# Feed-forward attention in units of one image on row and column tiles of the matmul array, and one power instruction for two expert tiles

### What is the reference?

```python
# B = 64 images, S = 65 tokens, D = 128, NH = 8 heads, dh = 16
def _L0_ffn_ref(x, Wq, bq, Wk, bk, Wv, bv, Wo, bo, g1, beta1, g2, beta2, Wg, bg, W1, b1, W2, b2):
    q = (x @ Wq + bq).reshape(B, S, NH, dh)
    k = (x @ Wk + bk).reshape(B, S, NH, dh)
    v = (x @ Wv + bv).reshape(B, S, NH, dh)
    scores = jnp.einsum('bqhd,bkhd->bhqk', q, k) / jnp.sqrt(jnp.float32(dh)).astype(x.dtype)
    attn = jax.nn.softmax(scores, axis=-1)
    ctx = jnp.einsum('bhqk,bkhd->bqhd', attn, v).reshape(B, S, D)
    sa = ctx @ Wo + bo
    x = _layernorm(x + sa, g1, beta1)
    t = x.reshape(-1, D)
    idx = jnp.argmax(t @ Wg + bg, axis=-1)
    ...            # h, y: the two matmuls of each expert, Gelu between; only expert idx counts
    return _layernorm(x + moe, g2, beta2)
```

### What was edited?

A unit becomes one whole image, eight heads, and is worked in two slots. The copy of the keys out of PSUM is now made four times by ScalarE, each with a per-row scale that keeps two of the heads, and the scores of an image are two matmuls on 64 rows each, into the two banks of `ps_h`. VectorE takes maxima, differences, sums and reciprocals of 8 heads at once; GpSimd multiplies the exponentials by the reciprocals. The transposes of the weights go back into the same columns of `ps_h` that held scores, so they wait until the next image's scores have been read. The contexts come out transposed, as 32-row column tiles into free columns of the first bank; this removes the transposes of the contexts. The scores of an image wait until the contexts of the image two before have been copied. The rank matmuls of F4 move from slot 3 to slot 5, and into `ps_a1`. In the expert stage one GpSimd power serves two tiles. Further lines, not shown, rename semaphores, move buffers and keep three groups instead of four in `x_ring`.

```diff
@@ -518,6 +516,10 @@
             pool.wait_ge(s_pads, 16 * (E + 4))
 
             def body(k, j, q):
+                if q % 2 == 0 and tile(k, 3):
+                    t, a = k - 3, q // 2
+                    upto(pool, s_mc, 3, t)
+                    nc.gpsimd.tensor_tensor(rs_m[:, 2 * a:2 * a + 2], ve_m[:, 2 * a:2 * a + 2], mhalf[:, 0:2], ALU.pow).then_inc(s_mr, 1)
...
-                if tile(k, 3):
-                    t, a = k - 3, (q + 1) % 2
-                    upto(pool, s_mc, 3, t)
-                    nc.gpsimd.tensor_tensor(rs_m[:, a:a + 1], ve_m[:, a:a + 1], mhalf[:, 0:1], ALU.pow).then_inc(s_mr, 1)
...
@@ -800,26 +798,16 @@
                 upto(pool, s_chain, 3, g)
                 nc.gpsimd.tensor_tensor(rs[0:S, :], ve[0:S, :], mhalf[0:S, :], ALU.pow).then_inc(s_r, 1)
 
-            def masked_k(g, u, p):
-
-                b, hf = u // 2, u % 2
-                upto(pool, s_s2p, UNITS, g, u - 1)
-                kv = kT[:, p, b * S:(b + 1) * S].unsqueeze(1).broadcast_to([D, UH, S])
-                mv = head_mask[:, hf * UH:(hf + 1) * UH].unsqueeze(2).broadcast_to([D, UH, S])
-                nc.gpsimd.tensor_tensor(km[:, u % 2, :, :], kv, mv, ALU.mult).then_inc(s_km, 1)
+            def attention_weights(g, b):
+
+                e = e2[:, b % 2, :, :].rearrange("p a n -> p (a n)").rearrange("p (h n) -> p h n", h=H)
+                upto(pool, s_er, GI, g, b + 1)
+                nc.gpsimd.tensor_tensor(e, e, sm2[:, b % 2, :].unsqueeze(2).broadcast_to([S, H, S]), ALU.mult).then_inc(s_en, 1)
 
...
-                masks(2, 3)
                 if A1:
                     rstd("a1", s_a1c, s_a1r, g1)
-                masks(4)
+                if F2:
+                    attention_weights(f2, 0)
+                    attention_weights(f2, 1)
                 if F3:
                     rstd("f3", s_f3c, s_f3r, f3)
...
@@ -844,9 +831,13 @@
                         pool.wait_ge(s_scat[p], 16 * GI * ((f3 - 2) // 2 + 1 if isinstance(f3, int) else j - 3))
                     nc.gpsimd.tensor_tensor(ts[:, p, :, 0:D], xr[:, :, :], beta1_bc[:, :].unsqueeze(1).broadcast_to([S, GI, D]),
                                             ALU.add).then_inc(s_t, 1)
-                masks(6, 7)
+                if F2:
+                    attention_weights(f2, 2)
                 if A1:
                     weights(g1, 0)
+                    weights(g1, 1)
+                if F2:
+                    attention_weights(f2, 3)
                 if F4:
                     upto(pool, s_t, 1, f4)
                     upto(pool, s_id, 1, f4)
...
-            def scores(g, u, pq):
-                b = u // 2
-                upto(pe, s_km, UNITS, g, u + 1)
-                if u == 0:
+            def scores(g, b, pq):
+
+                if b == 0:
                     upto(pe, s_q, 1, g)
-                upto(pe, s_s2, UNITS, g, u)
-                nc.tensor.matmul(ps_s[0:S, 0:UW], qT[:, pq, b * S:(b + 1) * S],
-                                 km[:, u % 2, :, :].rearrange("p h s -> p (h s)"), start=True, stop=True)\
-                    .then_inc(s_s2p, 1)
-
-            def exp_transposes(g, u):
-                upto(pe, s_e2, UNITS, g, u + 1)
-                upto(pe, s_eT, UNITS, g, u)
-                upto(pe, s_cx, UNITS, g, u)
-                for h in range(UH):
-                    mm = nc.tensor.transpose(ps_e[0:S, h * S:(h + 1) * S], e2[:, u % 2, h * S:(h + 1) * S], ident[0:S, 0:S])
+                    upto(pe, s_k, HR, g)
+                upto(pe, s_s2, GI, g, b)
+                upto(pe, s_eT, GI, g, b - 1)
+                upto(pe, s_cT, GI, g, b - 1)
+                cols = slice(b * S, (b + 1) * S)
+                for t in range(2):
+                    rows = slice(64 * t, 64 * t + 64)
+                    mm = nc.tensor.matmul(ps_h[0:S, t * 512:t * 512 + SW].rearrange("p (r n) -> p r n", r=HR), qT[rows, pq, cols],
+                                          kT[rows, pq, :, cols], start=True, stop=True)
+                mm.then_inc(s_s2p, 1)
+
+            def weight_transposes(g, b):
+
+                upto(pe, s_en, GI, g, b + 1)
+                upto(pe, s_cT, GI, g, b)
+                upto(pe, s_s2, GI, g, b + 2 if b < GI - 1 or g < G - 1 else GI)
+                for h in range(H):
+                    c0 = (h // 4) * 512 + (h % 4) * S
+                    mm = nc.tensor.transpose(ps_h[0:S, c0:c0 + S], e2[:, b % 2, h // 4, (h % 4) * S:(h % 4 + 1) * S], ident[0:S, 0:S])
                 mm.then_inc(s_eTp, 1)
 
-            def contexts(g, u, pq):
-                b, hf = u // 2, u % 2
-                upto(pe, s_eT, UNITS, g, u + 1)
-                if u == 0:
+            def contexts(g, b, pq):
+
+                upto(pe, s_eT, GI, g, b + 1)
+                if b == 0:
                     upto(pe, s_v2, 1, g)
-                c0 = 300 + (u % 2) * UH * VW
-                for h in range(UH):
-                    hd = hf * UH + h
-                    mm = nc.tensor.matmul(ps_e[0:S, c0 + h * VW:c0 + (h + 1) * VW], eT[:, u % 2, h * S:(h + 1) * S],
-                                          va[:, pq, b, hd * VW:(hd + 1) * VW], start=True, stop=True)
+                for r in range(HT):
+                    for t in range(4):
+                        h = HT * t + r
+                        mm = nc.tensor.matmul(ps_h[32 * t:32 * t + 32, CX0:CX0 + S],
+                                              va[:, pq, b * 4 + t, 2 * r:2 * r + 2, :].rearrange("p r n -> p (r n)"),
+                                              eT[:, h // 4, (h % 4) * S:(h % 4 + 1) * S], start=(r == 0), stop=(r == HT - 1))
                 mm.then_inc(s_cp, 1)
...
-                    gc_, uc, pc, C_ = (f3, 7, p, F3) if slot == 0 else (f2, slot - 1, 1 - p, F2)
-                    if F2:
-                        if slot == 5 and F4:
-                            upto(pe, s_base, 1, f4)
-                        scores(f2, slot, 1 - p)
+                    gc_, bc, pc, C_ = (f3, GI - 1, p, F3) if slot < 2 else (f2, slot // 2 - 1, 1 - p, F2)
+                    if F2 and slot % 2 == 0:
+                        scores(f2, slot // 2, 1 - p)
...
-                        upto(pe, s_cT, 1, f3)
+                        upto(pe, s_cT, GI, f3)
+                        if F1:
+                            upto(pe, s_xaT, 1, f1)
+                        else:
+                            upto(pe, s_gt, 1, f3 - 1)
...
-                    if C_:
-                        exp_transposes(gc_, uc)
+                    if C_ and slot % 2 == 0:
+                        weight_transposes(gc_, bc)
...
-                        if F3:
-                            upto(pe, s_cx, UNITS, f3)
-                            if F1:
-                                upto(pe, s_xaT, 1, f1)
-                            else:
-                                upto(pe, s_gt, 1, f3 - 1)
-                            for b in range(GI):
-                                mm = nc.tensor.transpose(ps_f[:, b * S:(b + 1) * S], cx[:, p, b, :], ident[0:S, 0:S])
-                            mm.then_inc(s_cTp, 1)
...
-                    if C_:
-                        contexts(gc_, uc, pc)
-                    if F4 and slot == 3:
+                    if C_ and slot % 2 == 1:
+                        contexts(gc_, bc, pc)
+                    if F4 and slot == 5:
                         upto(pe, s_oh, 1, f4)
-                        if F2:
-                            upto(pe, s_s2, UNITS, f2, slot + 1)
+                        if A1:
+                            upto(pe, s_sub1, 2, g1)
                         upto(pe, s_base, 1, f4 - 1)
                         upto(pe, s_pos, 1, f4 - 1)
-                        c0, c1 = RANK0, RANK0 + GI * E
-                        nc.tensor.matmul(ps_s[0:S, c0:c1], triu[:, :], ohb[:, :, :].rearrange("p b e -> p (b e)"),
+                        c0, c1 = 0, GI * E
+                        nc.tensor.matmul(ps_a1[0:S, c0:c1], triu[:, :], ohb[:, :, :].rearrange("p b e -> p (b e)"),
                                          start=True, stop=False)
                         for sh in range(1, GI):
-                            nc.tensor.matmul(ps_s[0:S, c0 + sh * E:c1], ones[0:S, 0:S],
+                            nc.tensor.matmul(ps_a1[0:S, c0 + sh * E:c1], ones[0:S, 0:S],
                                              ohb[:, 0:GI - sh, :].rearrange("p b e -> p (b e)"),
                                              start=False, stop=(sh == GI - 1))
                         for b in range(GI):
-                            mm = nc.tensor.matmul(ps_s[0:S, c1:c1 + E], ones[0:S, 0:S], ohb[:, b, :],
+                            mm = nc.tensor.matmul(ps_a1[0:S, c1:c1 + E], ones[0:S, 0:S], ohb[:, b, :],
                                                   start=(b == 0), stop=(b == GI - 1))
                         mm.then_inc(s_rp, 1)
                     if T and 0 < slot < 6:
...
-                    gc_, uc, C_ = (f3, 7, F3) if slot == 0 else (f2, slot - 1, F2)
```

(128 more changed lines are left out.)

46 lines of the change are left out of this document (3 added, 43 removed).

### Where does the old version spend its time?

One profiled execution on the slowest core, in us unless ns is written; L12 is line 12 of the kernel. 1 busy time (PEld: TensorE's weight loads), 2 busy tenths in 40 slices (PEclk: granted clock), 3 DMA queues, 4 the chain that ended last, 5 costly groups with the idle time before them and its releaser, 6 DMA issues.

```text
span 1015.9 us, 19986 instructions
## 1 busy us (share of the span) xinstructions
PE 878.4 (86%) x6474; PEld 748.1 (74%) x6475; DVE 668.8 (66%) x2334; ACT 502.8 (49%) x1059; POOL 408.2 (40%) x495
## 2 busy tenths in 40 slices
PE   2489888999999999999999999999898888478881
PEld 1377777878887888878788887878787766468770
DVE  7255565595969687786969687775745555446662
ACT  1235455565565555565565556443343232068770
POOL 7011011132334435352524434252433444448995
PEclk9679899999999998999999999997675765579996
DMA  8675244133140404133140400000000140024434
GB/s 183 156 172 121 47 95 101 39 64 78 25 99 10 107 2 106 34 75 66 42 96 12 106 2 12 1 13 1 12 1 11 46 158 5 15 60 54 54 47 102
DMA packets 75762, 61.66 MB, mean 61 GB/s; under 512 B 8120, under 2 KB 72348, under 8 KB 75484
## 3 DMA queue, kind: packets, MB, share of 16 engines
q1 hardware_dynamic: 64684, 54.58, 23.1%
q0 software_dynamic: 7808, 4.83, 3.7%
q10 hardware_dynamic: 3184, 1.14, 0.6%
HBM read 51.45 MB, written 11.75 MB: 62 GB/s over the span
## 4 chain that ended last, share of the span: by engine, by line
PE 44%; issue 17%; POOL 16%; DVE 16%; SPq 3%; ACT 2%; DMA 1%; POOLq 0%; DVEq 0%; ACTq 0%
PE ps_t L898 8%; PE ps_a L942 4%; POOL rows_by_expert L856 4%; PE ps_e L929 4%; PE ps_s L909 3%; DVE x_ring L1402 3%; POOL rs_m L531 3%; PE ps_a L1056 3%; PE ps_a L1038 3%; PE ps_a L973 3%; POOL km L809 2%; POOL rs_f L801 2%; PE ps_e L918 2%; PE ps_f L966 2%; POOL h_rows L526 2%
## 5 line engine op out<-in xcount | busy, mean ns | idle before, releaser
L898 PE MATMUL ps_t<-xd,w_tok 124*128 124x256 f32 x672 | 210.0, 434 | 19.5 <-DVE xd L1575 19.5
L898 PEld LDWEIGHTS ps_t<-xd,w_tok 124*128 124x128 f32 x672 | 126.7, 203 | 44.3 <-issue 20.2
L1189 ACT ACTIVATE eT<-ps_e 65x260 f32<-65x260 f32 x128 | 49.1, 383 | 186.7 <-PE ps_e L918 185.1
L1189 ACT ACTIVATE xd<-arena 28x896 f32<-28x896 f32 x96 | 106.5, 1115 | 30.2 <-DMA arena<-in_x 28.4
L1530 DVE RECIPROCAL rcx<-ps_e 65x4 f32<-65x4 f32 x128 | 22.4, 175 | 140.9 <-PE ps_e L929 140.2
L809 POOL TENSOR_TENSOR km<-kT,head_mask 128x260 f32<-128x260 f32 x128 | 79.6, 631 | 81.7 <-PE ps_s L909 81.4
L801 POOL TENSOR_TENSOR rs_f<-ve_f,mhalf 65x4 f32<-65x4 f32 x32 | 38.5, 1203 | 172.5 <-DVE ve_f L1392 172.5
L918 PEld LDWEIGHTS ps_e<-ident,e 65*65 65x65 f32 x512 | 54.9, 160 | 59.8 <-issue 51.0
L929 PE MATMUL ps_e<-va,eT 65*65 65x17 f32 x1024 | 90.2, 223 | 7.8 <-ACT eT L1189 7.6
L909 PE MATMUL ps_s<-km,qT 128*65 128x260 f32 x256 | 94.7, 456 | 2.4 <-POOL km L809 1.3
L929 PEld LDWEIGHTS ps_e<-va,eT 65*65 65x65 f32 x1024 | 83.0, 157 | 16.2 <-ACT eT L1189 11.8
(11 more groups left out here) (244 smaller groups left out, 1989.1 us busy)
## 6 DMA issues: line engine op xcount, KB each, us to landing
arena<-in_x SPq DMA_DIRECT2D x192, 196.0 KB
osb<-rows_by_expert SPq DMA_DIRECT2D x40, 66.0 KB, 1.9
h_rows<-h SPq DMA_DIRECT2D x16, 130.0 KB
out<-h_rows SPq DMA_DIRECT2D x1, 2080.0 KB, 8.3
arena<-in_L_ffn_W SPq DMA_DIRECT2D x1, 2048.0 KB, 8.4
arena<-in_L_tok_W SPq DMA_DIRECT2D x1, 1176.0 KB, 5.7
h_rows<-hT_all SPq DMA_DIRECT2D x2, 512.0 KB
rows_by_expert<-ts,pos_i POOLq DMA_INDIRECT x64, 2.2
```

Source lines behind the costliest of these rows:

```text
L898: mm = nc.tensor.matmul(ps_t[:, 0:GI * NPP], w_tok[0:KP, s, :], xd[0:KP, :, s, :], start=(s == 0), stop=(s == STEPS - 1))
L1189: nc.scalar.activation(dst, src, ACT.Copy).then_inc(s, 1)
```

### How long did it take before?

| what | value |
|---|---|
| time, median of 3 runs | 1012.65 us (1010.28 to 1020.99) |
| the profiled execution's own time, and its span | 1017.64 us, 1015.9 us |
| TensorE busy over the span | 878.4 us (86%) |
| VectorE, ScalarE, GpSimd busy | 668.8 (66%), 502.8 (49%), 408.2 us (40%) |
| TensorE busy from 400 to 550 us | 144.51 of 150 us |
| VectorE, ScalarE, GpSimd busy from 400 to 550 us | 117.35, 85.66, 63.26 us |
| two starts of the F1 normalisation one pass apart (chain) | 498.44 and 544.45 us |
| two starts of the expert stage's power four tiles apart (chain) | 978.03 and 988.16 us |

### What was expected?

TensorE was taken to bound the main loop; 6 to 9 us of waits, partly absorbed by 2 us open, against 4.6 us saved gave about +1 us a pass, near +16 us over 16 passes: 1026 us, range 962 to 1080 us.

### What happened to the run time?

Slower: a run takes 23.1% more time than it did.

The changed kernel takes 1248.96 us (median of 4 runs, 1244.79 to 1249.41) beside 1014.81 us before (4 runs, 1010.28 to 1020.99): a ratio of 1.231, 95% interval 1.226 to 1.237. The profiled execution's own time is 1249.16 us.

The account below looks back on a forecast made before the run.

Parts of the forecast that it names:

- What the tiles save: Main loop, TensorE: side-by-side tiles cut scores by 1.75 us, contexts by 2.6 us, and drop context transposes; at most 4.6 us a pass.
- The waits: Main loop, TensorE: three waits for transposes, about 1 us each, three for scores, 1 to 2 us each; 6 to 9 us a pass.
- The step that failed: Full main-loop passes: 6 to 9 us of waits, 2 us open, 4.6 us saved; about +1 us a pass, near +16 us in 16.
- The passes without patch products: Passes lacking patch products: a longer chain through one image, made up for by its shorter matmuls; no net change.
- The expert stage: Expert stage, 2.5 us a tile: one power goes per two tiles, but ScalarE already takes 2.1 to 2.4 us; under 4 us won.
- The rival of the prediction: Main loop: tiles side by side, waits in existing gaps, 4 us a pass won, 955 us; faster by over 1% had 0.38.

### Why was the prediction wrong?

The prediction was 1026 us, about 1% slower; the kernel took 1249 us, 23% slower. The main cause: the new waits make TensorE stop six times a pass, and the granted clock (1.00 is 2.4 GHz, 0.50 is 1.2 GHz) falls to its lower level for much of each pass, so that all of TensorE's work there, the patch products and the slice attention included, runs slower. The mean clock of a full pass went from 0.96 to 0.68 and the pass from 45.9 to 64.9 us. With the waits alone added to the kernel before, every matmul as it was, a pass took 61.5 us at a clock of 0.78 and the kernel 1215 us beside 1023; with the waits moved away from the changed kernel, its tiles kept, it took 1046 us instead of 1249.

- **What the tiles save was right in kind and somewhat too large.** The prediction allowed at most 4.6 us a pass if the tiles ran side by side: 1.75 from the scores, 2.6 from the contexts, and the contexts' transposes. An image's contexts took 0.41 us instead of twice 0.43 (1.8 us a pass), and its scores 0.67 us behind a stop, or 0.59 behind other matmuls (with the waits moved away), instead of twice 0.44 (0.8 to 1.2 us a pass). With the waits moved away a pass at a clock of 1.00 had 40.2 us of TensorE, where the kernel before had 43.4 us in a pass at 1.00: about 3.2 us saved.
- **The waits were right in place and in sum.** The prediction named three waits for the transposes, about 1 us each, and three for the scores, 1 to 2 us each: 6 to 9 us a pass, some of it absorbed by about 2 us of idle time that was there. TensorE is idle for 7.5 us of a pass, 1.5 us before: the scores wait for ScalarE's copy of the contexts, 5.3 us and up to 2.4 us each, and the transposes for VectorE's subtraction, 1.8 us and up to 0.7 us each.
- **The step that failed** is the sum: 6 to 9 us of waits, some of it absorbed by 2 us of idle time, 4.6 us saved, so about +1 us a pass. It charged each wait its own length and left the rest of the pass at the clock that the profile before showed. Of the 64.9 us, about 40 are the work at the full clock, 7.5 are stops, and the remaining 17 are the lower clock (64.9 - 40.2 - 7.5). That it is the clock, and not something else behind the waits, showed when unread matmuls were put ahead of them: 14 matmuls more a pass, still 4.9 us of stops in most passes, a clock of 0.91 to 1.00, and a pass of 50 to 56 us instead of 65. The sum was also multiplied by 16 full passes, where eleven have the patch products as well; these eleven took 195.5 us more, 17.8 each instead of 1.
- **The fall outlasts the stop.** In a stop of 2.4 us the clock went to 1.2 GHz and stayed there for about 30 us, 16 of them with TensorE busy without a gap (554.3 to 570.2 us of the trace); behind another stop of 2.0 us in the same pass it was back within a few us. What decides was not found. The Trainium skill, "TensorE: Matmul & The Clock Gate", section "A second HAM failure mode: psum-queue depth-cycling", tells of a bf16 kernel in which short idle times between groups of matmuls, as the work cycles through PSUM banks, come often enough to make the clock swing between its two levels; the trace agrees on the swing, with 0.5 to 2.4 us of idle time at a time and a mean clock of 0.68.
- **The passes without patch products** were priced at nothing, on the ground that shorter matmuls make up for a longer chain through one image. From the last group's start to the first write of the expert stage it took 249.2 us instead of 228.7: TensorE was busy for 19 us less (168.3 instead of 187.3) but idle for 39 us more, at a mean clock of 0.60 instead of 0.65.
- **The expert stage** was forecast to win under 4 us, on the ground that ScalarE's work of 2.1 to 2.4 us a tile bounds it. It lost 17 us: 114.0 us instead of 97.4 from first to last write, and 114.2 us when this part alone was put on the kernel before. The ground was misread: four Gelus of 0.367 us overlap, and 156 of them are 44.3 us of busy time, 1.1 us a tile and not 1.5. ScalarE was busy for only 67.8 of the 97.4 us; GpSimd was busy for 87.8 us and set the pace, with about 0.25 us of idle time a tile. A pair's power stands ahead of the write of an older tile that is ready, and waits 1.2 us or more for the second variance, whose tile waits for a buffer that an earlier write must free. With the power put behind that write the stage took 104.3 us; in the remaining 7 us GpSimd waits once for each pair, some 0.5 us, for the multiplication behind the power.
- **The rival of the prediction** (tiles side by side, waits in gaps, 4 us a pass won, 955 us) had the first half right. The waits did not fall into gaps.

What stays open: with the tiles undone and the same order kept, the kernel took 1260 us, but some of its passes ran at a clock of 0.94 and 54 us and others at 0.77 to 0.80 and 63 to 64 us, with stops of 4.5 to 5.1 us in both. So equal stops can leave the clock high or low, and what decides between the two was not found. Nor was it separated whether matmuls on a part of the array, or simply shorter ones, weigh on the clock by themselves: with the waits moved away and the tiles kept, a pass with 2.2 us of stops had a clock of 0.80, where a pass of the kernel before with 2.5 us had 1.00. They are not needed for most of the loss: the waits alone, without any tile, brought 192 us.

### What carries over to other kernels?

In a loop that TensorE bounds, do not charge a new wait its own length only: look at the granted clock of the stretch and ask what it would be with that stop, because a few stops of one or two microseconds can slow all matmuls of the pass, whichever part of the kernel they belong to. When a buffer is shared to make units larger, put the copy that frees it ahead of other work in the copying engine's queue, and put work of TensorE between the producer's result and its own next use; here these two moves were worth 203 us. An instruction that serves two items in an in-order queue must stand behind work that is already ready, and saves nothing where the wait for the second item is longer than the instruction.

### What did the runs show of the hardware?

- In the changed kernel the granted clock went to 1.2 GHz at stops of TensorE of 1.0 to 2.4 us, in each pass at the same places, and it could stay there for about 30 us, 16 of them with TensorE busy without a gap.
- One program can have passes in both states: 54.4 us at 0.94 and 64.3 us at 0.77, with the same instructions and nearly the same stops (4.9 and 4.5 us).
- Two matmuls on 64 rows each and four on 32 columns each ran side by side in fp32: contexts of eight heads went from 0.86 to 0.41 us, scores from 0.88 to 0.67 us near the full clock. The Trainium skill, "TensorEngine Tiling (Array Packing)", section "PSUM Bottleneck", says that tiling speeds up TensorE but not the emptying of PSUM; the trace agrees in that TensorE then waited for the copy of the contexts and the reading of the scores. Here it was the copy's place more than its speed: ScalarE was busy for only 27 of 64.9 us, and with the copy earlier in its queue and the transposes later most of these waits went.
- A power of 128x2 on GpSimd took 0.72 to 0.87 us ahead of a write of rows, and mostly 1.1 to 1.3 us where it overlapped one; a power of 128x1 took as long beside a write (1.14 to 1.33 us) and 0.56 to 0.58 us in the first two tiles.
